# Forty dBu products of a selective scan moved from GpSimd to VectorE

## The diff under test

Of the scans from 704 to 1023, those with `k % 8 == 7` (40 of them) get their product from VectorE: in slot `q`, behind scan `q`, VectorE makes the product for scan `q + 2`, into the same buffer that GpSimd would have filled. GpSimd leaves these out. VectorE's products count on a semaphore of their own, `dv_dbu`, and whoever waited for a count of products now waits for the part of each engine.

```diff
+DBU_DVE = [k for k in range(704, NSCAN) if k % 8 == 7]
+
+def dbu_split(k):
+    n = sum(j < k for j in DBU_DVE)
+    return k - n, n
...
+                def wait_dbu(k):
+                    by_pool, by_dve = dbu_split(k)
+                    s.wait_ge(S.s_dbu, by_pool)
+                    if by_dve > 0:
+                        s.wait_ge(S.dv_dbu, by_dve)
...
-                            s.wait_ge(S.s_dbu, 16 * (n - 1))
+                            wait_dbu(16 * (n - 1))
...
-                            s.wait_ge(S.s_dbu, kk + 1)
+                            wait_dbu(kk + 1)
...
                     v.wait_ge(S.s_exp, k + 1)
-                    v.wait_ge(S.s_dbu, k + 1)
+                    if k in DBU_DVE:
+                        v.wait_ge(S.dv_dbu, dbu_split(k + 1)[1])
+                    else:
+                        v.wait_ge(S.s_dbu, dbu_split(k + 1)[0])
...
+                def dbu_here(k):
+                    c, si = divmod(k, 128)
+                    gg, r = divmod(si, 16)
+                    ng, j = divmod(r, 4)
+                    rr = 32 * c + 4 * gg + j
+                    n = 8 * c + gg
+                    v.wait_ge(brs[n % 2], 16 * (n // 2 + 1))
+                    v.wait_ge(rps[rr % R_REP], 16 * (rr // R_REP + 1))
+                    v.wait_ge(S.s_scan, k - R_DB + 1)
+                    v.tensor_tensor(dbu[:, k % R_DB, :], rep[:, rr % R_REP, 1, :], brep[:, n % 2, ng, :],
+                                    ALU.mult).then_inc(S.dv_dbu, 1)
...
                     if 0 <= q < NSCAN:
                         scan_of(q)
+                    if q + 2 in DBU_DVE:
+                        dbu_here(q + 2)
...
-                    if 0 <= q + 3 < NSCAN:
+                    if 0 <= q + 3 < NSCAN and q + 3 not in DBU_DVE:
                         dbu_of(q + 3)
```

More of the change, by code:

```diff
@@ L615, in build @@
     ac_set ac_wc ac_wu ac_xn ac_xt ac_u ac_bp ac_ge ac_de ac_dl ac_ct ac_vt ac_st ac_ht ac_stt ac_ou ac_xe ac_em
-    dv_set dv_wu dv_bn dv_gl dv_g dv_du dv_cv po_du dv_v dv_z dv_s dv_m dv_hs dv_hm dv_et dv_tk
+    dv_set dv_wu dv_dbu dv_bn dv_gl dv_g dv_du dv_cv po_du dv_v dv_z dv_s dv_m dv_hs dv_hm dv_et dv_tk
     po_set po_lx po_ln po_halo
@@ L809, in _ @@
                         if c > 1:
-                            s.wait_ge(S.s_dbu, 128 * (c - 1))
+                            wait_dbu(128 * (c - 1))
                         s.dma_start(bd_h[c % 2], b_sb[:]).then_inc(S.s_bst, 16)
```

## The program it belongs to

```python
xn = layernorm(x)                                   # x: 16 x 2048 x 1024
u, v  = split(xn @ in_proj_w.T + in_proj_b, 2)
delta = softplus(u @ delta_proj_w.T)
A     = -exp(a_log)                                 # 1024 x 16 states
Bmat  = (u @ b_proj_w.T + b_proj_b)                 # 8 groups x 16 states
u_conv = silu(causal_conv(u))
dA  = exp(delta[..., None] * A)
dBu = (delta * u_conv)[..., None] * Bexp            # Bexp: Bmat repeated over the channels
h   = dA * h + dBu ;  y = sum_n h * c_param         # scan along the sequence
attn = y * silu(v)
hid  = swiglu(xn @ w1_shared)                       # routed: 8 experts, top 2 of a softmax gate
ffn  = swiglu(xn @ w_shared_in) @ w_shared_out + sum_e wdense[:, e] * (hid @ w2[e])
out  = x + attn + ffn
```

## The kernel as it stood

| | |
|---|---|
| time, median of 3 | 2376.56 us (2373.85 to 2384.66) |
| profiled execution, its own time | 2367.36 us |
| span of its slowest core (core 0) | 2365.7 us |
| spans of all cores | 2338.3 to 2365.7 us |
| busy share of the span: TensorE, VectorE, ScalarE, GpSimd | 71%, 68%, 53%, 71% |
| chain that ended last: DMA, issue, VectorE, GpSimd, TensorE | 29%, 20%, 15%, 14%, 10% |

### Its profile

One profiled execution on the slowest core, in us unless ns is written; L12 is line 12 of the kernel. 1 busy time (PEld: TensorE's weight loads), 2 busy tenths in 40 slices (PEclk: granted clock), 3 DMA queues, 4 the chain that ended last, 5 costly groups with the idle time before them and its releaser, 6 DMA issues.

```text
span 2365.7 us, 36737 instructions; the slowest of 8 cores (2338.3 to 2365.7 us)
## 1 busy us (share of the span) xinstructions
PE 1671.8 (71%) x8410; PEld 715.6 (30%) x8410; DVE 1614.2 (68%) x1831; ACT 1245.8 (53%) x2074; POOL 1683.2 (71%) x1539
## 2 busy tenths in 40 slices
PE   4543387798779686867668766977797788556575
PEld 1211133343334232322323322423333333223232
DVE  2574289897989698758769688869786978560000
ACT  3543376556646564536446544766566656442232
POOL 2473378677868585658748777988888989785686
PEclk9766699999889888879789868988999989878898
DMA  8498963887588779788888737766776678636887
GB/s 215 130 130 180 108 212 136 183 138 168 150 189 126 171 167 211 145 157 155 185 181 137 154 105 149 209 149 159 189 207 151 156 176 235 126 78 96 167 121 133
DMA packets 186737, 374.49 MB, mean 158 GB/s; under 512 B 29006, under 2 KB 62926, under 8 KB 184480
## 3 DMA queue, kind: packets, MB, share of 16 engines
q1 hardware_dynamic: 125952, 255.55, 41.2%
q0 software_dynamic: 60576, 116.61, 32.7%
HBM read 435.69 MB, written 127.48 MB: 238 GB/s over the span
## 4 chain that ended last, share of the span: by engine, by line
DMA 29%; issue 20%; DVE 15%; POOL 14%; PE 10%; ACT 5%; another core or an unknown queue 3%; SPq 3%; DVEq 1%; POOLq 0%; ACTq 0%
POOL dbu L1374 10%; DVE h L1078 9%; DMA out<-xtok,xf 9%; DMA ring<-wsb 5%; DMA out<-ost 5%; PE pG L1534 3%; PE pG L1624 2%; ACT pA L910 2%; SPq L869 2%; DMA hrow<-wst 2%; DMA dud<-du 2%; PE pG L1600 2%; DMA brep<-bd 2%; DMA w1s<-wu 1%
## 5 line engine op out<-in xcount | busy, mean ns | idle before, releaser
L1374 POOL TENSOR_TENSOR dbu<-rep,brep 128x512 bf16<-128x512 bf16 x1024 | 1191.5, 1248 | 343.8 <-DVE h L1078 280.8
L1078 DVE TENSOR_TENSOR_SCAN h<-pA,state,dbu 128x512 bf16<-128x512 f32 x768 | 945.7, 1267 | 204.2 <-POOL dbu L1374 168.5
L910 ACT ACTIVATE pA<-rep,acol 128x512 f32<-128x512 bf16 x1024 | 702.6, 689 | 627.7 <-DVE h L1078 578.4
L1534 PE MATMUL pG<-xnT,ring 128*128 128x512 bf16 x1536 | 408.1, 418 | 125.5 <-DMA ring<-wsb 98.5
L1663 PE MATMUL pG<-w1s,xn 128*128 128x512 bf16 x1136 | 299.4, 418 | 129.4 <-DMA w1s<-w2b,xf 70.1
L1078 DVE TENSOR_TENSOR_SCAN h<-pA,dbu 128x512 bf16<-128x512 f32 x256 | 302.7, 1208 | 101.2 <-ACT pA L910 80.5
L1527 PE MATMUL pY<-h,csel 128*32 128x512 bf16 x1024 | 109.9, 418 | 218.2 <-DVE h L1078 217.5
L1534 PEld LDWEIGHTS pG<-xnT,ring 128*128 128x128 bf16 x1536 | 153.0, 105 | 338.3 <-issue 209.1
L1663 PEld LDWEIGHTS pG<-w1s,xn 128*128 128x128 bf16 x1136 | 113.1, 105 | 287.4 <-issue 194.0
L921 ACT ACTIVATE tt<-pG 128x512 f32<-128x512 f32 x256 | 148.3, 582 | 64.4 <-PE pG L1534 39.3
L1041 ACT ACTIVATE xtok<-pG,xf 128x512 f32<-128x512 f32 x142 | 96.2, 678 | 145.5 <-PE pG L1663 130.6
(11 more groups left out here) (141 smaller groups left out, 1791.8 us busy)
## 6 DMA issues: line engine op xcount, KB each, us to landing
rep<-dud SPq DMA_DIRECT2D x256, 256.0 KB
ring<-wsb SPq DMA_DIRECT2D x230, 256.0 KB
brep<-bd SPq DMA_DIRECT2D x64, 512.0 KB
w2b<-w POOLq DMA_DIRECT2D x32, 512.0 KB
xtok<-x SPq DMA_DIRECT2D x30, 512.0 KB, 8.6
dud<-dlt SPq DMA_DIRECT2D x16, 512.0 KB, 3.3
dud<-du SPq DMA_DIRECT2D x64, 128.0 KB
out<-ost SPq DMA_DIRECT2D x32, 256.0 KB, 5.9
```

The costliest lines, as they stand in the source:

```text
L910: sc.activation(pA[:, k % R_DA, :], rep[:, rr % R_REP, 0, :], AF.Exp, scale=acol[:, col:col + 1]).then_inc(S.s_exp, 1)
L1078: v.tensor_tensor_scan(h[:, k % R_H, :], pA[:, k % R_DA, :], dbu[:, k % R_DB, :], 0.0 if c % 4 == 0 else state[:, si:si + 1], ALU.mult, AL ...
L1374: g.tensor_tensor(dbu[:, k % R_DB, :], rep[:, rr % R_REP, 1, :], brep[:, n % 2, ng, :], ALU.mult).then_inc(S.s_dbu, 1)
L1534: ins = t.matmul(bank, lhs[:, 128 * kc:128 * (kc + 1)], xnT[:, c % 2, :, kc, :], start=(kc == 0), stop=(kc == 7))
```

## Forecast, written ahead of the run

GpSimd was taken to set the pace; its relief and VectorE's slack both allowed about 50 us, of which half was expected: 2376.6 - 24, about 2352 us, range 2325 to 2386.

## Timing with the edit

Run time went down by 0.82%.

With the change the kernel takes 2355.97 us (median of 20 executions; 2371.98 us for the kernel before, also 20). The ratio is 0.9918 with a 95% interval of 0.9889 to 0.9947: faster by 0.8%. Executions fall into a fast and a slow state; medians here are over all of them, every ratio compares the fast ones alone, so that it is not the quotient of the medians, and all six profiled executions are fast.

What follows compares the result with a forecast made beforehand.

Steps and rivals of the forecast that it cites:

- the bound of about 50 us: Scans 704 to 1023: GpSimd's relief and VectorE's remaining slack both allow a gain of about 50 us.
- GpSimd bounds the stage: From 1500 to 2120 us GpSimd sets the pace: VectorE waits 125.7 us for products, GpSimd 3.2 us for scans.
- What GpSimd is freed of: 40 products moved off GpSimd free 40 x 1.387 = 55 us, or 50 us by the price inside a train of four.
- What a product costs VectorE: VectorE's 40 new products cost 1.82 us each, like its `du` product of the same shape and type: 73 us.
- VectorE's slack: VectorE's waits for GpSimd's products, 121 us in 320 scans, of which 48 us would remain after the change.
- the two bounds: GpSimd's freed 50 to 55 us and VectorE's remaining slack of 48 us, both allowing about 50 us.
- Half of the bound is lost: Only half of about 50 us is gained: engines nearly equally loaded, five coupling buffers, each VectorE product ahead of a scan.
- the `du` rows: VectorE's `du` took 0.39 us beside other GpSimd work, 3.23 us beside a train of four products.
- the slower case: Each new VectorE product waits out a train, 129 us, and GpSimd idles another 11 us: about 2395 us; slower has chance 0.18.
- The tail: The stretch after the last scan, where VectorE is idle, doesn't change.

Runs made afterwards that it cites:

- relief alone: Against the kernel before, GpSimd leaves out the 40 products and nobody makes them: stage 567.4 us against 603.0, ratio 0.9888.
- price alone: Against the kernel before, VectorE makes the 40 products as well while GpSimd still makes all: stage 615.5 us against 603.0, ratio 1.0123.

## Afterwards

### Why the prediction was right, and which of its terms were off

The prediction was 2352 us, 24 us less than before; measured were 2356.0 us against 2372.0 us, 16 us less, and a ratio of 0.9918. The place of the gain was read rightly. That the size came near is partly luck: the bound of about 50 us was too large (35.6 us were there to gain), and the half that was taken of it came from no sum. In the stage that the change touches, from scan 704 to the last scan, the traces show 18.7 us less (603.0 to 584.2 us).

**The main cause.** In this stage GpSimd's products set the pace of the scans, and 40 of them fewer are worth 35.6 us: with these 40 products left out and made by nobody, the stage took 567.4 us. VectorE's making them gave 16.8 us of that back, nearly all through one effect. VectorE's product has both operands in SBUF and stalls while GpSimd runs its own products, until a whole train of these (products back to back) is over. With one of the two operands taken from PSUM, at the same place and with the same waits for buffers, the product took 0.66 us without exception and the stage 568.6 us, within 1.2 us of no product at all. The same instruction with both operands in SBUF took 1.59 us in the mean and the stage 591.7 us.

**GpSimd bounds the stage: right.** The prediction read it from VectorE's 125.7 us of waiting for products against GpSimd's 3.2 us of waiting for scans. When GpSimd was relieved the stage shrank; when VectorE got the 40 products and GpSimd kept them, it grew by 12.5 us.

**What GpSimd is freed of: too large.** The prediction said 40 x 1.387 = 55 us, or 50 us by a train of four. The 1.387 us is the mean length of a record, and records of neighbouring products overlap: the row of these products before the change gives 392.4 us busy for 327 of them, 1.20 us each, thus 48 us. The time in which GpSimd was not idle fell by 43.8 us when it left the products out (524.1 to 480.4 us), 1.09 us each. That is close to the time from the start of one product in a train to the start of the next, 1.11 us in the median. 8.1 us came back as longer idle time, the rest is the 35.6 us.

**What a product costs VectorE: too large.** The prediction took 1.82 us from the `du` product, which has the same shape. Measured was 1.33 us in the mean, 53 us in place of 73. Of the 121 us that the prediction counted as VectorE's slack, its waits for products, that leaves 68 us and not 48, so the two bounds were not equal: GpSimd's relief was the smaller. The price is no property of the instruction; it depends on how much of GpSimd's work lies in its way: 0.40 us where the product met none, and 1.90 us in the mean where GpSimd kept all its products. The mean of `du` itself fell from 1.84 to 1.13 us with the change, but also to 1.41 us where GpSimd kept all its products; why it fell there is open.

**"Half of the bound is lost": about right as a share, partly wrong in reason.** 18.7 of 35.6 us remained. The prediction explained the loss by two nearly equally loaded engines, five shared buffers and the product's place ahead of a scan. Load and place alone cost 1.2 us, less than the error, as the product with an operand in PSUM shows. The loss came from the stall, and the buffers pass it on: GpSimd fills them during the stall and then waits for a scan. On the slowest core that wait went from 3.2 us to 20.6 us. The prediction had seen the stall in the `du` rows (0.39 us and 3.23 us) and had it in its mean price, but as a loss of its own it kept it for the slower case.

**The slower case didn't come.** The prediction's strongest way to a slower kernel wanted every product to wait out a train for 3.23 us. Of 320 products 61 overlapped three products of GpSimd and took 3.09 us; 80 met none and took 0.40 us. The stall also runs in time in which VectorE would partly have waited anyhow: the interval into the scan behind the product grew from 1.70 to 2.71 us, while the other seven scans of each eight together became 1.47 us faster (13.37 to 11.90 us). The difference, about 0.47 us for each of 40 products, is the gain.

**The tail: right.** The prediction had it unchanged; behind the last scan the kernel took 243.7 us before and 246.3 us after.

The Trainium skill (SBUF — State Buffer, "Who interferes with whom") says that a VectorE instruction with two SBUF inputs contends with a GpSimd instruction that reads SBUF, and that one with at most one SBUF input, outside the modes in which VectorE uses both ports, does not. The runs agree: the same instruction took 0.66 us with one operand in PSUM and 1.59 us in the mean with both in SBUF. The Trainium skill also says (SBUF — State Buffer, "Summary: rules for kernel authors") that the one of the two that issues second is blocked until the first one finishes. Here the measurement differs and decides: the product that began inside a train of five of GpSimd's products ended 0.28 us after the last of them, 3.28 us after its own start, and not behind the one that ran when it began.

### What to carry to other kernels

Before moving work from GpSimd to VectorE, look at where the operands lie and at what GpSimd does at that moment: here a product with both operands in SBUF cost 0.40 us beside no product of GpSimd and 3.09 us where it met three, and the time an idle engine has left doesn't cover a stall that stands in front of the next scan. When records of an engine overlap, price work taken off it by the time from start to start or by busy time over count (here 1.11 and 1.20 us, where 1.09 us was freed), not by the mean length of a record (1.39 us). Split such a move in two runs, relief alone and price alone, and measure the stage instead of the whole.

### What had not been expected of the hardware

With the change, VectorE's stall lasts for a train and not for one instruction of GpSimd: where a product overlapped three of GpSimd's it took 3.09 us, and its end followed the end of the last one by 0.29 us in the median, for one, two and three overlapped products alike. In 9 of the 240 cases VectorE's product slipped in between two of a train. What ends the train is mostly the number of buffers. Of the 61 products that overlapped three of GpSimd's, 46 were let go when GpSimd had no free buffer left: its next product began 1.62 us later or more, released by a scan. In the other 15 GpSimd's next instruction issued a transfer. Where GpSimd kept all products and VectorE made its 40 besides, into none of the five buffers, 47 of 320 overlapped four and took 4.28 us.

GpSimd's products show hardly a sign of being held up in turn: their records were 1.393 us long in the mean before and 1.385 us with the change, and in a train the next began 1.11 us after the last in the median in both.
